# A fused low-rank FFN kernel: the last quarter of W's products and the last first-half set of M are moved ahead in TensorE's order

## The diff under test

The product steps and their sizes stay. Their order changes: `multiply_w(3, 3)` comes before batch 1's first output; `multiply_m(3, 0)` goes to between `multiply_b(2)` and `multiply_head(2)`, into the four `out_ps` banks, where it used `g_ps`, `tok_ps` and `bx_ps`; the outputs that were put off (quarter 3 of batch 0 and batch 1) are done earlier, so batch 1 ends before batch 2's outputs begin. The list of output banks, the order of the stores and the slots for x follow. In `routing`, one product over all four token groups replaces four, and `turn_z` waits for it once.

```diff
-STORE_ORDER = (quarters(0, 0, 1, 2) + quarters(1, 0, 1, 2) + quarters(2, 0, 1) + quarters(0, 3) + quarters(1, 3)
-               + quarters(2, 2, 3) + [(b, q) for b in range(3, BATCH) for q in range(QUARTERS)])
+STORE_ORDER = (quarters(0, 0, 1, 2) + quarters(1, 0) + quarters(0, 3) + quarters(1, 1, 2, 3)
+               + [(b, q) for b in range(2, BATCH) for q in range(QUARTERS)])
...
-LATE_LOADS = [((3, 3), (0, 0)), ((4, 0), (0, 1)), ((3, 0), RING[1]), ((3, 1), RING[2]), ((4, 1), (0, 2)), ((4, 2), (1, 0)),
-              ((4, 3), (1, 1)), ((5, 0), (1, 2)), ((5, 1), A_SLOT), ((5, 2), (2, 0)), ((5, 3), (2, 1)), ((6, 0), (0, 3)),
-              ((6, 1), (1, 3)), ((6, 2), (2, 3)), ((6, 3), (3, 2)), ((7, 0), (3, 3)), ((7, 1), (4, 0)), ((7, 2), (4, 1)),
+LATE_LOADS = [((3, 3), (0, 0)), ((4, 0), (0, 1)), ((3, 0), RING[1]), ((3, 1), RING[2]), ((4, 1), A_SLOT), ((4, 2), (0, 2)),
+              ((4, 3), (1, 0)), ((5, 0), (0, 3)), ((5, 1), (1, 1)), ((5, 2), (1, 2)), ((5, 3), (1, 3)), ((6, 0), (2, 0)),
+              ((6, 1), (2, 1)), ((6, 2), (2, 3)), ((6, 3), (3, 2)), ((7, 0), (3, 3)), ((7, 1), (4, 0)), ((7, 2), (4, 1)),
...
-OUT_ORDER = (chunks(0, 0, 12) + chunks(1, 0, 12) + chunks(2, 0, 8) + chunks(0, 12, 16) + chunks(1, 12, 16)
-             + chunks(2, 8, 16) + [(b, c) for b in range(3, BATCH) for c in range(CH)])
+OUT_ORDER = (chunks(0, 0, 12) + chunks(1, 0, 6) + chunks(0, 12, 16) + chunks(1, 6, 16)
+             + [(b, c) for b in range(2, BATCH) for c in range(CH)])
 OUT_BANK = ([0, 1, 2, 3, 4, 0, 1, 2, 4, 0, 1, 2]
-            + [3, 4, 0, 1, 2, 3, 4, 0, 1, 2, 3, 4]
-            + [0, 1, 2, 3, 0, 1, 2, 3] + [4, 5, 0, 1] + [2, 3, 4, 5]
-            + [0, 1, 2, 3, 4, 5, 0, 1]
-            + [2, 3, 4, 5, 4, 5, 4, 5, 0, 1, 2, 3, 4, 5, 0, 1] * 2
+            + [3, 4, 0, 5, 4, 5] + [0, 1, 2, 3] + [4, 5, 0, 1, 2, 3, 4, 5, 0, 1]
+            + [2, 3, 4, 5, 0, 1, 2, 3, 4, 5, 0, 1, 2, 3, 4, 5]
+            + [0, 1, 4, 5, 4, 5, 4, 5, 0, 1, 2, 3, 4, 5, 0, 1]
+            + [2, 3, 4, 5, 4, 5, 4, 5, 0, 1, 2, 3, 4, 5, 0, 1]
             + [(2 + n) % 6 for n in range((BATCH - 5) * CH)])
...
 (ScalarE)
             copy_zt(1)
+            high_g(3)
+            middle_g(3)
             copy_bx(2)
+            copy_m(3, 0)
             exp(2)
             copy_zt(2)
-            high_g(3)
-            middle_g(3)
-            copy_m(3, 0)
...
 (VectorE, routing)
-                for t in range(SUB):
-                    dve.tensor_tensor(z_sb[:, t, :, :],
-                                      hold_sb[:, t, 0:RANK].unsqueeze(1).to_broadcast([P, EXPERTS, RANK]),
-                                      route[:, t, :].unsqueeze(2).to_broadcast([P, EXPERTS, RANK]), ALU.mult).then_inc(z_ready, 1)
+                each = [P, SUB, EXPERTS, RANK]
+                dve.tensor_tensor(z_sb[:, :, :, :], hold_sb[:, :, 0:RANK].unsqueeze(2).to_broadcast(each),
+                                  route[:, :, :].unsqueeze(3).to_broadcast(each), ALU.mult).then_inc(z_ready, 1)
...
             finish(0, 8, 12)
-            finish(1, 0, 5)
+            split_g(3)
+            finish(1, 0, 6)
             routing(2)
-            finish(1, 5, 12)
-            split_g(3)
-            finish(2, 0, 8)
             finish(0, 12, 16)
-            finish(1, 12, 16)
-            finish(2, 8, 9)
+            finish(1, 6, 16)
+            finish(2, 0, 5)
             routing(3)
-            finish(2, 9, 16)
+            finish(2, 5, 16)
...
 (TensorE)
             turn_z(1)
             multiply_w(3, 2)
 
-            multiply_out(1, 0, 4)
+            multiply_w(3, 3)
+
+
+            multiply_out(1, 0, 3)
             multiply_b(2)
-            multiply_out(1, 4, 5)
+            outputs_left(1, 2)
+            multiply_m(3, 0)
             multiply_head(2)
-            multiply_out(1, 5, 9)
-
-            multiply_w(3, 3)
+
+            multiply_out(1, 3, 6)
+            multiply_out_behind(3, 0, 0, 12)
+            multiply_out(1, 6, 13)
             turn_z(2)
-            multiply_out(1, 9, 12)
-
+            multiply_out(1, 13, 16)
 
             multiply_out(2, 0, 4)
-            outputs_left(1, 11)
-            pe.wait_ge(hold_ready, 3)
-            pe.wait_ge(zt_ready, 3)
-            multiply_m(3, 0)
-            multiply_out(2, 4, 8)
-            set_copied(3, 0)
-            multiply_out(0, 12, 16)
-            multiply_out(1, 12, 16)
             multiply_b(3)
-            multiply_out(2, 8, 9)
+            multiply_out(2, 4, 5)
             multiply_head(3)
-            multiply_out(2, 9, 14)
+            multiply_out(2, 5, 13)
             turn_z(3)
-            multiply_out(2, 14, 16)
+            multiply_out(2, 13, 16)
```

More of the change, by code:

```diff
@@ L169, in adaln_ffn_kernel @@
         out_bank = out_ps + g_ps
-        m_bank = [out_ps] * 3 + [g_ps + [tok_ps, bx_ps]] + [out_ps] * 4
         hl_ps = tok_ps[:, 0:EG]
@@ L437, in copy_m @@
                 for s in range(STRIPS):
-                    act.activation(m_sb[:, g, q, s, :], m_bank[n][s][:, :], ACT.Copy).then_inc(m_ready, 1)
+                    act.activation(m_sb[:, g, q, s, :], out_ps[s][:, :], ACT.Copy).then_inc(m_ready, 1)
             def copy_bx(b):
@@ L659, in multiply_m @@
             def multiply_m(q, g):
-                n = SETS.index((q, g))
                 pe.wait_ge(g_ready, q + 1)
@@ L665, in multiply_m @@
                         rows = slice(s * QUAD, (s + 1) * QUAD)
-                        pe.matmul(m_bank[n][s][:, :], fold_raw[rows, g, :], g_parts[q][rows, k, :], start=(k == 0), stop=False)
+                        pe.matmul(out_ps[s][:, :], fold_raw[rows, g, :], g_parts[q][rows, k, :], start=(k == 0), stop=False)
                 for s in range(STRIPS):
@@ L670, in multiply_m @@
                         j = (i + s) % STRIPS
-                        mm = pe.matmul(m_bank[n][s][j * QUAD:(j + 1) * QUAD, :],
+                        mm = pe.matmul(out_ps[s][j * QUAD:(j + 1) * QUAD, :],
                                        hd_sb[rows, ROUNDS * s + g, :, :].rearrange("p e r -> p (e r)"), be_sb[rows, part],
@@ L698, in turn_z @@
             def turn_z(b):
+                pe.wait_ge(z_ready, b + 1)
                 for t in range(SUB):
-                    pe.wait_ge(z_ready, b * SUB + t + 1)
                     mm = pe.transpose(bx_ps[:, t * P:(t + 1) * P], z_sb[:, t, :, :].rearrange("p e r -> p (e r)"), ident_sb[:, :])
```

## The program it belongs to

```python
def cond(x, A, B, ids):                       # per batch: rank 16
    Bx  = einsum('bni,bri->bnr', x, B[ids])
    return einsum('bnr,bor->bno', Bx, A[ids])

def ffn(y, W_base, b_base, W_gate, A, B):     # 8 experts, rank 16, top 2
    result  = einsum('bnd,od->bno', y, W_base) + b_base
    probs   = softmax(einsum('bnd,ed->bne', y, W_gate))
    top_p, top_i = top_k(probs, 2);  top_p /= sum(top_p)
    route_w = sum(one_hot(top_i, 8) * top_p[..., None], axis=-2)
    h       = einsum('bnd,erd->bner', y, A) * route_w[..., None]
    return result + einsum('bner,eor->bno', h, B)

x: (8, 512, 2048) float32;  W_base: (2048, 2048);  out = x + ffn(cond(x, A, B, ids), ...)
```

## Where the time went without the edit

| what | before |
|---|---|
| median of 3 runs | 238.81 us (238.35 to 239.87) |
| the profiled execution, its own time | 238.1 us |
| its span | 236.4 us |
| PE busy | 229.6 us (97%), x1135 |
| DVE busy | 129.0 us (55%), x268 |
| ACT busy | 35.1 us (15%), x68 |
| POOL busy | 23.2 us (10%), x50 |
| DMA moved | 88.57 MB, 374 to 375 GB/s over the span |
| chain that ended last | PE 84%, DMA 13%, SPq 1% |

### One profiled run, no edit

How to read it: one execution, slowest core, us unless ns; L and a number is a source line. 1 busy time by engine, 2 the same in 40 slices (tenths; PEclk the granted TensorE clock), 3 DMA queues, 4 the chain that set the end, 5 groups by cost and what they waited for, 6 DMA issues and landing times.

```text
span 236.4 us, 2964 instructions
## 1 busy us (share of the span) xinstructions
PE 229.6 (97%) x1135; PEld 93.8 (40%) x1135; DVE 129.0 (55%) x268; ACT 35.1 (15%) x68; POOL 23.2 (10%) x50
## 2 busy tenths in 40 slices
PE   7899999999999999999999999999999999999993
PEld 3334753433443344344342532342344235244441
DVE  0102220202556474396783982894399389579983
ACT  2110102212200410102301104310431001011000
POOL 2101010001002000100020020011001101101000
PEclk9999999999999999999999999999999999999999
DMA  5999999999999999999999999999969995924996
GB/s 197 311 402 425 412 420 417 421 419 420 421 419 421 420 421 422 420 424 430 385 383 423 428 424 426 421 417 347 349 226 427 309 419 225 395 97 177 388 410 266
DMA packets 16576, 88.57 MB, mean 375 GB/s; under 512 B 2290, under 2 KB 5490, under 8 KB 6578
## 3 DMA queue, kind: packets, MB, share of 16 engines
q1 hardware_dynamic: 10514, 58.00, 61.4%
q0 software_dynamic: 4160, 29.62, 30.2%
q10 hardware_dynamic: 1888, 0.75, 1.2%
HBM read 54.82 MB, written 33.55 MB: 374 GB/s over the span
## 4 chain that ended last, share of the span: by engine, by line
PE 84%; DMA 13%; SPq 1%; DVE 0%; issue 0%; DVEq 0%
PE out_ps L718 31%; PE g_ps L655 16%; PE g_ps L718 16%; DMA m_sb<-WT 13%; PE bx_ps L685 11%; PE out_ps L671 3%; PE out_ps L666 2%; PE tok_ps L733 2%; PE bx_ps L701 1%; PE tok_ps L695 1%; SPq L240 1%; PE g_ps L671 0%; DVE x_sb L603 0%; PE g_ps L666 0%; PE tok_ps L741 0%
## 5 line engine op out<-in xcount | busy, mean ns | idle before, releaser
L718 PE MATMUL out_ps<-zt_sb,m_sb 128*128 128x512 f32 x168 | 77.7, 596 | 0.0
L603 DVE SCALAR_TENSOR_TENSOR x_sb<-out_ps,bias_sb,x_sb 128x512 f32<-128x512 f32 x74 | 53.5, 747 | 16.4 <-PE out_ps L718 12.7
L655 PE MATMUL g_ps<-m_sb,a_sb 128*128 128x512 f32 x128 | 57.4, 597 | 1.1 <-DVE a_sb L248 0.7
L718 PEld LDWEIGHTS out_ps<-zt_sb,m_sb 128*128 128x128 f32 x168 | 31.0, 190 | 38.9 <-issue 34.1
L718 PE MATMUL g_ps<-zt_sb,m_sb 128*128 128x512 f32 x86 | 42.4, 602 | 0.0
L655 PEld LDWEIGHTS g_ps<-m_sb,a_sb 128*128 128x128 f32 x128 | 23.6, 190 | 30.9 <-issue 29.5
L603 DVE SCALAR_TENSOR_TENSOR x_sb<-g_ps,bias_sb,x_sb 128x512 f32<-128x512 f32 x37 | 27.2, 748 | 12.7 <-PE g_ps L718 10.8
L685 PE MATMUL bx_ps<-x_sb,b_sb 128*32 128x512 f32 x224 | 26.0, 595 | 0.0
L718 PEld LDWEIGHTS g_ps<-zt_sb,m_sb 128*128 128x128 f32 x86 | 15.5, 189 | 20.6 <-issue 17.2
L388 POOL DMA_DIRECT2D out<-x_sb x24 | 12.8, 532 | 97.7 <-DVE x_sb L603 97.7
L438 ACT ACTIVATE m_sb<-out_ps 128x512 f32<-128x512 f32 x28 | 14.5, 602 | 26.3 <-PE out_ps L671 24.7
(11 more groups left out here) (80 smaller groups left out, 99.2 us busy)
## 6 DMA issues: line engine op xcount, KB each, us to landing
x_sb<-xT SPq DMA_DIRECT2D x28, 1024.0 KB, 15.9
out<-x_sb POOLq DMA_DIRECT2D x24, 1024.0 KB, 8.1
m_sb<-WT SPq DMA_DIRECT2D x16, 1024.0 KB, 12.0
out<-x_sb SPq DMA_DIRECT2D x7, 512.0 KB, 3.6
m_sb<-xT SPq DMA_DIRECT2D x3, 1024.0 KB, 18.2
out<-m_sb POOLq DMA_DIRECT2D x3, 1024.0 KB, 8.5
m_sb<-EgT SPq DMA_DIRECT2D x1, 1088.0 KB, 11.2
be_sb<-BeT SPq DMA_DIRECT2D x1, 1024.0 KB, 13.1
```

Source lines behind the costliest of these rows:

```text
L603: dve.scalar_tensor_tensor(out=x, in0=out_bank[OUT_BANK[n]][:, :], scalar=bias_sb[:, c:c + 1], in1=x, op0=ALU.add, op1=ALU.add).then_inc(o ...
L655: mm = pe.matmul(g_ps[q % 2][:, :], a_sb[:, c, :, :].rearrange("p b r -> p (b r)"), w_ring[:, s, i, :], start=(c == 0), stop=(c == CH - 1))
L718: pe.matmul(out_bank[OUT_BANK[n]][:, :], m_sb[:, b // STRIPS, c // QC, b % STRIPS, (c % QC) * P:(c % QC + 1) * P], zt_sb[:, b % Z_SLOTS, : ...
```

## Expected

TensorE, busy for 97% of the span, was taken to bound the kernel. The terms -0.4 + 0.3 + 0.26 + 0.1 summed to +0.26 us, about nothing; the forecast was 238.9 us, range 238.0 to 240.0 us.

## Measured

Run time went up by 0.72%.

| what | before | after |
|---|---|---|
| median | 238.46 us (20 runs) | 240.18 us (20 runs) |
| ratio, 95% interval | 1 | 1.0072, 1.0056 to 1.0087 |
| the profiled execution's span | 236.4 us | 238.0 us |
| PE busy | 229.6 us (97%) | 230.1 us (97%) |
| DVE busy | 129.0 us (55%), x268 | 126.7 us (53%), x244 |

A forecast was written before the change was run, and what follows sets the result against it.

The forecast's parts named there:

- The forecast sum: Whole kernel: -0.4 + 0.3 + 0.26 + 0.1 = +0.26 us, about nothing.
- the band of 1% either way: Whole kernel's time: within 1% was given 0.91, faster by over 1% 0.03, slower by over 1% 0.06.
- the later stores: Batch 1's stores come later, but slots are still free some 25 us before their products need them; no cost in the sum.
- the chain before runs on TensorE without a break: Kernel before: the chain of waits stays on TensorE from 16 us to 231 us, busy for 97% of the span.
- The last W step: It would start at 90.9 us, but its transfer lands at 91.1 us; 0.3 us of waiting taken.
- The small terms: Around B, M, head and routing: -0.4 us for grouping, +0.26 us for bank order, +0.1 us for a bank wait.
- B, M and head standing together: One change to 128-row outputs instead of three, at about 0.2 us each; gives back 0.4 us.
- the bank order 5, 4, 5: The three outputs behind the head take 3.03 us instead of 2.77 us, as in batch 3; costs 0.26 us.
- The wait for a bank behind the routing: Seventh output needs a bank freed 0.75 us later; the single z product saves perhaps 0.2 us; 0.1 us taken.
- The strongest other side: DMA idles near 100 us, lost transfers return as x waits in batches 5 to 7: 242 us; slower by over 1% 0.06.

## Review

### Why the prediction was wrong

The prediction was 238.9 us, range 238.0 to 240.0; it was 240.18 us. It said no change to speak of, and the kernel became slower by 0.7%: inside the band of 1% either way that was given 91 per cent, and above the top of the range. The forecast sum was +0.26 us, which gives 238.7 us on the measured 238.46 us, and the measured difference is 1.7 us.

**The main cause: a store that gates an M step.** Two waits make up the loss, and this one is the larger. (x(2, 2) is quarter 2 of batch 2.) With x(2, 0) and x(2, 2) exchanged in their places in memory, so that the late store no longer lies under M's copies, the kernel took 238.92 us instead of 240.18 us. After the change the store of x(2, 2) landed at 147.4 us, 11.1 us after its issue, where before it took 8.5 us; ScalarE copies a set of M over that slot and could not begin, and TensorE stood still for 0.88 us at batch 3's second M step. The store was no later in its issue (136.3 against 136.7 us). More than half of the delay comes from the store of the quarter before it, which had been issued only 2.6 us earlier, where it used to be 17 us earlier and the last store of any kind 10.5 us; the two now shared a DMA that was full (busy share 1.01 from 130 to 145 us, 423 GB/s). With the two stores exchanged alone it landed in 9.6 us, TensorE did not wait and the kernel took 239.36 us. That accounts for 1.5 of the 2.6 us, where landings behind the unchanged order spread by 0.8 us between traces (11.0 to 11.8 us); what made up the rest wasn't settled. With two x loads held back it landed in 10.3 us, TensorE did not wait either, and the kernel took 239.16 us. But more loads are not what the change brought: four were issued between 120 and 131 us in both kernels, and at the store's issue four were under way before and three after.

**The step that failed.** The prediction put the later stores at nothing. I wrote "Stores of batch 1 come later, but slots are still free some 25 us before their products need them". That asked only when a slot is needed for the next x. One slot is also needed for M, by ScalarE, and the profile before said so: ScalarE idled 1.69 us on `out<-m_sb`, until 145.27 us, and its copies ended 0.8 us before TensorE wanted them. That was a store with almost no slack, in the stretch after the edited lines, and the change moved both the stores and the loads around it. I read TensorE's and VectorE's rows and left ScalarE's list of waits unused. That slack turned into the wait of 0.88 us. The prediction also said that the chain before runs on TensorE without a break from 16 us on; it holds one load of W, from 46.63 us and 16.90 us long, under which TensorE idled for only 0.2 us. It changes nothing in the sum, but it was a sign that transfers land just in time here.

**The last W step: mechanism right, size off.** W's last step was moved ahead to where its transfer lands. I took 0.3 us of waiting for a transfer that lands at 91.1 us when the step could start at 90.9 us. It was 0.67 us: the start came 0.57 us late and the step took 0.10 us longer. Three things were left out. TensorE was 0.23 us earlier in that execution while the landing stayed at 91.0 us; the 90.9 us came from the chain of waits, which puts the start of the product behind the W step 0.16 us later than TensorE's timeline does (90.90 against 90.74 us), so that the step could have started at 90.51 us; and the step behind the wait took longer (3.70 us of busy time against 3.60 us). The size is that of one trace: in the three other kernels that had the step in this place its start came 0.2, 0.5 and 1.1 us late. Its price on the time shows only once the store's gate is open: with the quarters exchanged and the W step three outputs later the kernel took 238.42 us, 0.5 us less than the 238.92 us with the quarters exchanged alone. With the gate shut, the later W step gave nothing that was seen (240.31 us in four runs).

**The small terms.** B, M and head standing together was to give back 0.4 us, and the bank order 5, 4, 5 to cost 0.26 us. The three outputs behind the head took 3.02 us as forecast, the third of them with its weights held for 0.81 us until VectorE had emptied the bank of the first, and the outputs that stood behind B and M alone no longer have their 0.2 us each. The Trainium skill ("TensorEngine Tiling (Array Packing)", section "Key Properties") states that changing the tiling mode drains TensorE; the trace of the kernel before agrees with it: the first 128-row output behind a B or head step took 1.06 us instead of 0.86 us, and four outputs behind the M step 3.63 us instead of 3.43 us. The wait for a bank behind the routing came where I put it, but larger: four outputs took 3.70 us where 3.43 us is the rule, so 0.27 us instead of 0.1 us. Together these are -0.4 + 0.25 + 0.27, about +0.1 us. The kernel with both waits removed fits this: from the W step before the last to the second M step of batch 3 it needs 60.91 us against 60.76 us before. Its time, 238.42 us against 238.37 us, is too coarse to tell 0.1 us.

**The strongest other side** was that late stores leave the DMA idle near 100 us and the lost transfers come back as waits for x in batches 5 to 7, at 242 us. Half of that happened. Between 110 and 115 us the DMA was 0.54 busy, 226 GB/s against 423 GB/s before. TensorE waited for no x, though, and whether the lost transfers are part of the slower store stayed open.

The Trainium skill ("DMA: Bandwidth & Descriptors", section "Queues, rings and completion order") states that each DMA engine goes round the queues that have work for it, a packet at a time. By that rule a store shares the engines with the loads on the other queue. The trace agrees: with the loads held back the store ahead landed in 6.9 instead of 9.2 us.

### What to carry to other kernels

When a reorder moves stores or loads, go through every engine's list of waits for ones that end on a DMA, also behind the edited lines and also where the wait costs nothing yet: a copy that ends 0.8 us ahead of its reader can become the wait that decides the end. With the DMA full, the same store landed 8.5 to 11.8 us after its issue here, as the order of the stores and loads around it changed, so bring the store that something waits for to the front, or let late data lie where nobody else needs the room. And a wait removed ahead of such a store was worth nothing here until the store's own wait was gone; measure the two together.

### What was not expected

In the kernel after, GpSimd's stores of 1 MB took 4.1 to 12.3 us to land, and the bytes are always the same. Between 113 and 139 us the quickest, 6.0 us, was the one issued at 113.5 us, in the half-idle stretch; the slowest, 12.3 us, was issued at 123.4 us, behind four stores in 10 us. And a store that was issued 0.5 us earlier (the later W step) landed no earlier.
